# A matmul tower on eight cores: three of four weight splits moved from ahead of a drain to beside its first tiles

## Chip, cores and metric

The kernel runs on the 8 cores of one Trainium2 chip, 256 rows of the batch on each, with no traffic between the cores. The metric is device time in microseconds, that of the slowest core.

## What is computed

```python
def ref(x, ...):                       # x: 2048 x 1024, float32
    linear_out = x @ linear_w + linear_b
    deep_out = silu(x @ deep1_w + deep1_b)
    deep_out = silu(deep_out @ deep2_w + deep2_b)
    cross_term = x * (x @ cross_w.T) + cross_b
    cross_out = cross_term @ proj_w + proj_b
    combined = concatenate([linear_out, deep_out, cross_out], axis=-1)
    combined = (combined - bn_mean) * rsqrt(bn_var + 1e-3) * bn_gamma + bn_beta
    out = silu(combined @ out_w + out_b)          # out_w: 3072 x 1024
    return layernorm(out) * ln_gamma + ln_beta
```

All weight matrices but out_w are 1024 x 1024.

## The kernel before

The weights come as a stream of 64 chunks of 512 KB (128 x 1024), loaded by the SP queue into a ring of six raw buffers (w_raw). Each chunk is split into a high and a low part so that products keep float32 accuracy: ScalarE copies it to the rounded type (split_hi, L395), VectorE subtracts that copy from the raw chunk (split_lo, L496). Both parts go into a ring of six buffers, w_split. The load of chunk c waits until chunk c - 6 is split; the split of chunk c waits until TensorE has used chunk c - 6.

Five layers run in the order deep1, cross, deep2, proj, linear (K = 8 tiles of 128 features each, 40 tiles in all, t = 0 to 39). Tile t accumulates in PSUM bank t % 8. Its 8 steps are a matmul of the high weights with both halves of the activations (L279, 512 columns) and one of the low weights with the high half (L284, 256 columns). The first layer, deep1, is different: its eight chunks come as wide pieces (LEAD, split at L387 and L488), it fills all eight banks side by side, and its last two chunks complete the tiles one after the other. From tile 8 on, the first of cross, chunk t belongs to tile t alone. Tile t waits for chunk t's split and until tile t - 8 has been read out of its bank (wait_bank_read; for the first three layers by the addition at L514).

Each tile is drained by ScalarE and VectorE: ScalarE copies the part of the low activations out of the bank (tile_low, L416), VectorE adds the other half (tile_total, L514), ScalarE applies Silu (tile_value, L443) and copies the result to the rounded type (tile_hi, L455), VectorE subtracts for the low half (tile_lo, L547). A cross tile has a product with x on VectorE (L527) and an addition of its bias on ScalarE (L449) in place of the Silu.

The order on ScalarE and on VectorE is written out by hand. After the first layer's chunks, chunks K to FIRST_IN_LOOP - 1, which are 8 to 11, are split one after the other. Then a loop over the 40 tiles drains tile t and splits chunk t + AHEAD, with AHEAD = 5, beginning with chunk 12 at t = 7. Within a step ScalarE's order is: low part of tile t, high half of tile t - 1, split, Silu of tile t; VectorE's is: total of tile t, low half of tile t - 1, split, and for deep2 the normalization. Chunks past 44 are split after the loop. Then come the output matmul over 24 chunks and the layer norm. GpSimd's queue loads three rows (L641 to L643) once TensorE has finished the tile that uses chunk 9.

Of the kernel before, what the change touches and what calls it, by code (L numbers as in the profile page):

```python
# [20 lines left out]
K = D // P  # L21
# [4 lines left out]
OUTER = 6  # L26
# [5 lines left out]
RAW = 6  # L32
SPLIT = 6
AHEAD = SPLIT - 1

FIRST_IN_LOOP = SPLIT + OUTER
RING = 4
BN_EPS, LN_EPS = 1e-3, 1e-6

# [42 lines left out]
def rec_tower(nc, x_t, stream, params, rows, out):  # L82
    ctx = ExitStack()
    with ctx:  # L84
# [74 lines left out]
        def layer_of(t):  # L159
            return LAYERS[t // K], t % K  # L160
# [15 lines left out]
        def wait_chunk_used(eng, c):  # L176
            if c < OUTER:
                eng.wait_ge(chunk_done, c + 1)
            elif c < K:
                eng.wait_ge(first_layer_done, WIDE if c == OUTER else K)  # L180
            else:
                eng.wait_ge(chunk_done, OUTER + c - K + 1)

        def x_piece_of(k):
            return next(i for i, (lo, hi) in enumerate(X_PIECES) if lo <= k < hi)

        def lead(tensor, i):

            c, lo, hi = LEAD[i]
            return tensor[:, c % RAW, lo:hi]  # L190

        def x_with(i):

            blocks = {k for k, _ in lead_steps(LEAD[i])} - {k for p in LEAD[:i] for k, _ in lead_steps(p)}
            return sorted({x_piece_of(k) for k in blocks})
# [9 lines left out]
        def bn_column(layer, m):  # L205

            return ("linear", "deep2", "proj").index(layer) * K + m
# [32 lines left out]
        @block.sync  # L240
        def _(sp):
            def load_x(i):
                lo, hi = X_PIECES[i]
                sp.dma_start(x_raw[:, lo:hi, :], x_t[lo:hi].rearrange("k p r -> p k r")).then_inc(x_loaded[i], 16)  # L244

            def lead_source(i):

                c, lo, hi = LEAD[i]
                if c % 2:
                    pair = stream[WIDE + lo // (2 * P):WIDE + hi // (2 * P), :, c // 2 * 2 * P:(c // 2 + 1) * 2 * P]  # L250
                    return pair.rearrange("m p n -> p m n")
                return stream[c // 2, :, lo:hi]

            def lead_target(i):

                return lead(w_raw, i).rearrange("p (m n) -> p m n", n=2 * P) if LEAD[i][0] % 2 else lead(w_raw, i)

            for i, (c, _, _) in enumerate(LEAD):
                for piece in x_with(i):
                    load_x(piece)  # L260
                if c >= RAW:
                    sp.wait_ge(w_ready, split_count(c - RAW))
                sp.dma_start(lead_target(i), lead_source(i)).then_inc(lead_loaded[i], 16)  # L263
            for c in range(K, CHUNKS):

                sp.wait_ge(w_ready, split_count(c - RAW))
                sp.dma_start(w_raw[:, c % RAW, :], stream[c]).then_inc(w_loaded[c % RAW], 16)
            for i, (r, lo, hi) in enumerate(STORES):

                sp.wait_ge(y_final, i + 1)  # L270
                sp.dma_start(out[r * P:(r + 1) * P, lo:hi], y[:, r, lo:hi]).then_inc(y_stored, 16)
            sp.wait_ge(y_stored, 16 * len(STORES))
# [105 lines left out]
        @block.scalar  # L378
        def _(act):
            def split_x_hi(i):  # L380
                lo, hi = X_PIECES[i]
                act.wait_ge(x_loaded[i], 16)
                nc.scalar.activation(x_split[:, lo:hi, 0, :], x_raw[:, lo:hi, :], ACT.Copy).then_inc(x_hi, 1)

            def split_lead_hi(i):
                act.wait_ge(lead_loaded[i], 16)
                nc.scalar.activation(lead(w_split[:, :, 0, :], i), lead(w_raw, i), ACT.Copy).then_inc(w_hi, 1)  # L387

            def split_hi(c):
                if c >= CHUNKS:  # L390
                    return

                act.wait_ge(w_loaded[c % RAW], 16 * ((c - K) // RAW + 1))
                wait_chunk_used(act, c - SPLIT)
                nc.scalar.activation(w_split[:, c % SPLIT, 0, :], w_raw[:, c % RAW, :], ACT.Copy).then_inc(w_hi, 1)  # L395


            act.wait_ge(ones_ready, 1)
            nc.scalar.activation(table_warm[:, :], ones[:, 0:1], ACT.Silu)
            for i, (c, _, _) in enumerate(LEAD):  # L400
                for piece in x_with(i):
                    split_x_hi(piece)
                if c >= SPLIT:
                    wait_chunk_used(act, c - SPLIT)
                split_lead_hi(i)

            def tile_low(t):

                layer, m = layer_of(t)
                wait_tile(act, t)  # L410
                if t >= RING:

                    wait_bank_read(act, t - RING)
                low, part = lows[:, t % RING, :], bank[:, t % BANKS, R:2 * R]
                if layer in TOTALLED:
                    done = nc.scalar.activation(low, part, ACT.Copy)  # L416
                else:
                    at = bn_column(layer, m)

                    act.wait_ge(bn_ready, 1)  # L420
                    done = nc.scalar.activation(low, part, ACT.Identity, bias=shift[:, at:at + 1],  # L421
                                                scale=scale[:, at:at + 1])
                done.then_inc(low_ready, 1)

            def tile_value(t):

                layer, m = layer_of(t)
                if layer in ("deep1", "deep2"):
                    at = (DEEP1_B if layer == "deep1" else DEEP2_B) + m

                    act.wait_ge(total_ready, TOTALLED.index(layer) * K + m + 1)
                    if layer == "deep1":
                        act.wait_ge(prm_loaded, 16)
                        to = vals
                        if t >= RING:

                            act.wait_ge(act_ready, t - RING + 1)
                    else:
                        to = silu_out
                        if m >= RING:  # L440

                            act.wait_ge(norm_ready, norm_count(layer, m - RING))
                    nc.scalar.activation(to[:, t % RING, :], totals[:, t % RING, :], ACT.Silu,  # L443
                                         bias=prm[:, at:at + 1]).then_inc(silu_ready, 1)
                elif layer == "cross":
                    act.wait_ge(prod_ready, m + 1)

                    act.wait_ge(act_ready, t - RING + 1)
                    nc.scalar.activation(vals[:, t % RING, :], x_prod[:, t % RING, :], ACT.Identity,  # L449
                                         bias=prm[:, CROSS_B + m:CROSS_B + m + 1]).then_inc(cross_ready, 1)  # L450

            def tile_hi(t):
                layer, m = layer_of(t)
                wait_value(act, t)
                nc.scalar.activation(dest[layer][:, m, 0, :], vals[:, t % RING, :], ACT.Copy).then_inc(val_hi, 1)  # L455

            for c in range(K, FIRST_IN_LOOP):
                split_hi(c)
            for t in range(TILES):

                tile_low(t)
                if t:
                    tile_hi(t - 1)
                if t + AHEAD >= FIRST_IN_LOOP:
                    split_hi(t + AHEAD)
                tile_value(t)
            tile_hi(TILES - 1)
            for c in range(TILES + AHEAD, CHUNKS):
                split_hi(c)

            for i, piece in enumerate(Z_PIECES):
                r, lo, hi, _ = piece

                act.wait_ge(z_biased, i + 1)
                nc.scalar.activation(y[:, r, lo:hi], z_out(piece), ACT.Silu).then_inc(silu_z, 1)  # L475
# [3 lines left out]
        def _(dve):  # L479
# [11 lines left out]
            def split_lo(c):  # L491
                if c >= CHUNKS:
                    return

                dve.wait_ge(w_hi, split_count(c))
                nc.vector.tensor_tensor(w_split[:, c % SPLIT, 1, :], w_raw[:, c % RAW, :],  # L496
                                        w_split[:, c % SPLIT, 0, :].bitcast(F32), ALU.subtract).then_inc(w_ready, 1)
# [49 lines left out]
                nc.vector.tensor_tensor(dest[layer][:, m, 1, :], vals[:, t % RING, :],  # L547
                                        dest[layer][:, m, 0, :].bitcast(F32), ALU.subtract).then_inc(act_ready, 1)

            for c in range(K, FIRST_IN_LOOP):  # L550
                split_lo(c)
            for t in range(TILES):
                tile_total(t)
                if t:
                    tile_lo(t - 1)
                if t + AHEAD >= FIRST_IN_LOOP:
                    split_lo(t + AHEAD)
                tile_norm(t)
            tile_lo(TILES - 1)
            for c in range(TILES + AHEAD, CHUNKS):  # L560
# [133 lines left out]
```

## Time and profile before

| | us |
|---|---|
| median of 3 runs | 199.12 (198.71, 199.12, 200.55) |
| profiled execution, its own time | 201.52 |
| span of its slowest core (core 6) | 199.7 |
| spans of all cores | 196.8 to 199.7 |
| TensorE busy on core 6 (share of the span) | 186.5 (93%) |
| VectorE busy | 128.7 (64%) |
| ScalarE busy | 110.8 (55%) |
| GpSimd busy | 13.6 (7%) |

The span is the time from the first to the last instruction of one core; the execution's own time also holds what lies around the spans. In the rows below PE is TensorE, DVE is VectorE, ACT is ScalarE; a number in brackets is the idle time of the engine ahead of the row, with what ended it.

### The profile page before, as it was taken

What the parts mean: (1) busy time and instruction counts of PE and PEld (TensorE: products, weight loads), DVE (VectorE), ACT (ScalarE), POOL (GpSimd) and SP (SyncE); (2) the same over time, 40 slices, a digit from 0 to 9 for tenths busy, and PEclk for the clock granted to TensorE, in tenths of its full rate; (3) what the DMA queues carried; (4) which work ended last, traced back from release to release, by engine and by line L of the source; (5) the groups of instructions that cost most, each with busy time, mean ns of one, the idle gap of its engine ahead of it and who ended that gap; (6) DMA issues with size and microseconds to landing.
All of it is one profiled execution on the core that took longest, in us unless ns stands there. A gap on an engine that the chain in (4) does not pass through costs nothing.

```text
span 199.7 us, 2753 instructions; the slowest of 8 cores (196.8 to 199.7 us)
## 1 busy us (share of the span) xinstructions
PE 186.5 (93%) x1018; PEld 161.7 (81%) x1018; DVE 128.7 (64%) x191; ACT 110.8 (55%) x183; POOL 13.6 (7%) x24
## 2 busy tenths in 40 slices
PE   7499995999999999999999999999999999999950
PEld 7488884888888888888888888888888888888840
DVE  1265668669999787789677776854433444334784
ACT  3354666899888767786766667833344334421120
POOL 2381000030000000000000000000000000000311
PEclk9789999699999999999999999999999999999995
DMA  4999998839986856458866564698666670000023
GB/s 46 323 278 298 322 304 256 290 15 257 386 285 197 249 197 203 141 186 210 218 201 201 187 183 175 202 282 240 187 164 194 199 204 10 0 3 0 0 107 105
DMA packets 13357, 37.47 MB, mean 188 GB/s; under 512 B 1296, under 2 KB 5008, under 8 KB 13344
## 3 DMA queue, kind: packets, MB, share of 16 engines
q1 hardware_dynamic: 12880, 35.66, 58.5%
q0 software_dynamic: 464, 1.64, 3.8%
q8 instruction: 8, 0.13, 0.3%
q14 instruction: 5, 0.04, 0.1%
HBM read 36.25 MB, written 1.05 MB: 187 GB/s over the span
## 4 chain that ended last, share of the span: by engine, by line
PE 75%; DMA 11%; DVE 6%; SPq 2%; ACT 2%; issue 1%; POOL 1%; POOLq 1%; DVEq 0%
PE bank L279 31%; PE bank L284 15%; DMA w_raw<-stream 11%; PE bank L353 10%; PE bank L354 10%; PE bank L356 10%; DVE w_split L496 2%; SPq L263 1%; DVE stats L573 1%; DVE bank L566 1%; SPq L244 1%; POOLq L84 1%; POOL rstd L649 1%; ACT y L475 1%; DVE y L589 1%
## 5 line engine op out<-in xcount | busy, mean ns | idle before, releaser
L496 DVE TENSOR_TENSOR w_split<-w_raw,w_split 128x1024 fp32r<-128x1024 f32 x56 | 68.4, 1224 | 37.0 <-ACT w_split L395 36.9
L395 ACT ACTIVATE w_split<-w_raw 128x1024 fp32r<-128x1024 f32 x56 | 58.9, 1053 | 30.5 <-PE bank L356 29.2
L279 PE MATMUL bank<-x_split,w_split 128*128 128x512 f32 x192 | 65.3, 411 | 4.8 <-ACT w_split L387 2.6
L279 PEld LDWEIGHTS bank<-x_split,w_split 128*128 128x128 f32 x192 | 35.9, 196 | 12.2 <-ACT w_split L387 2.9
L284 PE MATMUL bank<-x_split,w_split 128*128 128x256 f32 x192 | 45.7, 286 | 0.0
L284 PEld LDWEIGHTS bank<-x_split,w_split 128*128 128x128 f32 x192 | 35.1, 195 | 2.4 <-DVE w_split L488 0.2
L279 PE MATMUL bank<-cross_split,w_split 128*128 128x512 f32 x64 | 22.0, 396 | 0.0
L279 PE MATMUL bank<-h_split,w_split 128*128 128x512 f32 x64 | 22.0, 396 | 0.0
L488 DVE TENSOR_TENSOR w_split<-w_raw,w_split 128x1024 fp32r<-128x1024 f32 (+2 forms) x11 | 10.3, 935 | 11.0 <-ACT w_split L387 10.9
L284 PE MATMUL bank<-h_split,w_split 128*128 128x256 f32 x64 | 16.5, 279 | 0.0
L284 PE MATMUL bank<-cross_split,w_split 128*128 128x256 f32 x64 | 16.5, 279 | 0.0
L421 ACT ACTIVATE lows<-bank,shift,scale 128x256 f32<-128x256 f32 x16 | 9.0, 561 | 12.7 <-PE bank L279 12.7
L387 ACT ACTIVATE w_split<-w_raw 128x1024 fp32r<-128x1024 f32 (+2 forms) x11 | 9.1, 826 | 10.7 <-DMA w_raw<-stream 10.5
L353 PE MATMUL bank<-w_split,h_split 128*128 128x512 f32 (+1 forms) x40 | 13.8, 347 | 0.0
L354 PE MATMUL bank<-w_split,h_split 128*128 128x512 f32 (+1 forms) x40 | 13.7, 347 | 0.0
L353 PE MATMUL bank<-w_split,proj_norm 128*128 128x512 f32 (+1 forms) x40 | 13.6, 349 | 0.0
L353 PE MATMUL bank<-w_split,deep_norm 128*128 128x512 f32 (+1 forms) x40 | 13.6, 349 | 0.0
L279 PEld LDWEIGHTS bank<-cross_split,w_split 128*128 128x128 f32 x64 | 11.5, 188 | 2.2
L279 PEld LDWEIGHTS bank<-h_split,w_split 128*128 128x128 f32 x64 | 11.5, 188 | 2.2
L354 PE MATMUL bank<-w_split,proj_norm 128*128 128x512 f32 (+1 forms) x40 | 13.2, 349 | 0.0
L354 PE MATMUL bank<-w_split,deep_norm 128*128 128x512 f32 (+1 forms) x40 | 13.2, 349 | 0.0
L356 PE MATMUL bank<-w_split,h_split 128*128 128x512 f32 (+1 forms) x40 | 12.9, 347 | 0.0
(64 smaller groups left out, 232.7 us busy)
## 6 DMA issues: line engine op xcount, KB each, us to landing
w_raw<-stream SPq DMA_DIRECT2D x62, 512.0 KB, 4.9
w_raw<-stream SPq DMA_DIRECT2D x3, 256.0 KB, 6.9
x_raw<-x_t SPq DMA_DIRECT2D x3, 256.0 KB, 10.8
out_bias<-rows POOLq DMA_DIRECT2D x1, 512.0 KB, 6.0
ln_gamma<-rows POOLq DMA_DIRECT2D x1, 512.0 KB, 7.7
ln_beta<-rows POOLq DMA_DIRECT2D x1, 512.0 KB, 10.2
out<-y SPq DMA_DIRECT2D x2, 256.0 KB, 2.1
out<-y SPq DMA_DIRECT2D x2, 192.0 KB, 1.9
```

Source lines behind the costliest of these rows:

```text
L84: with ctx:
L244: sp.dma_start(x_raw[:, lo:hi, :], x_t[lo:hi].rearrange("k p r -> p k r")).then_inc(x_loaded[i], 16)
L279: return nc.tensor.matmul(bank[:, b, :], w, act[:, k, :, :].rearrange("p h r -> p (h r)"), start=k == 0, stop=k == K - 1)
L284: return nc.tensor.matmul(bank[:, b, 0:R], w, act[:, k, 0, :], start=False, stop=False)
L353: nc.tensor.matmul(z_out(p), hi, w_hi_part[:, p[1]:p[2]], start=q == 0, stop=False)
L354: nc.tensor.matmul(z_out(p), hi, w_lo_part[:, p[1]:p[2]], start=False, stop=False)
L356: last = nc.tensor.matmul(z_out(p), lo, w_hi_part[:, p[1]:p[2]], start=False, stop=q == 3 * K - 1)
L387: nc.scalar.activation(lead(w_split[:, :, 0, :], i), lead(w_raw, i), ACT.Copy).then_inc(w_hi, 1)
L395: nc.scalar.activation(w_split[:, c % SPLIT, 0, :], w_raw[:, c % RAW, :], ACT.Copy).then_inc(w_hi, 1)
L421: done = nc.scalar.activation(low, part, ACT.Identity, bias=shift[:, at:at + 1], scale=scale[:, at:at + 1])
L488: nc.vector.tensor_tensor(lead(w_split[:, :, 1, :], i), lead(w_raw, i), lead(w_split[:, :, 0, :], i).bitcast(F32), ALU.subtract).then_inc( ...
L496: nc.vector.tensor_tensor(w_split[:, c % SPLIT, 1, :], w_raw[:, c % RAW, :], w_split[:, c % SPLIT, 0, :].bitcast(F32), ALU.subtract).then_ ...
```

## The change

Chunk 8 alone is still split ahead of the loop. Chunks 9, 10 and 11 are split within it, beside tiles 0, 1 and 2. Tiles 3 to 6 have no split beside them, and from tile 7 on chunk t + 5 is split, as before. Both engines' orders change in the same way; nothing else does.

```diff
-FIRST_IN_LOOP = SPLIT + OUTER
+        def split_with(t):
+            if t < SPLIT + OUTER - K - 1:
+                return K + 1 + t
+            return t + AHEAD if t + AHEAD >= SPLIT + OUTER else None
 # ScalarE
-            for c in range(K, FIRST_IN_LOOP):
-                split_hi(c)
+            split_hi(K)
             for t in range(TILES):
                 tile_low(t)
                 if t:
                     tile_hi(t - 1)
-                if t + AHEAD >= FIRST_IN_LOOP:
-                    split_hi(t + AHEAD)
+                if split_with(t) is not None:
+                    split_hi(split_with(t))
                 tile_value(t)
 # VectorE
-            for c in range(K, FIRST_IN_LOOP):
-                split_lo(c)
+            split_lo(K)
             for t in range(TILES):
                 tile_total(t)
                 if t:
                     tile_lo(t - 1)
-                if t + AHEAD >= FIRST_IN_LOOP:
-                    split_lo(t + AHEAD)
+                if split_with(t) is not None:
+                    split_lo(split_with(t))
                 tile_norm(t)
```

## Rows read from the trace of the kernel before

**Rows 1.** The cores, span and mean granted clock of four of them
```profile
core 0: 197.9 us, clock 0.987
...
core 4: 197.2 us, clock 0.981
core 5: 197.8 us, clock 0.978
core 6: 199.7 us, clock 0.973
```

**Rows 2.** Waits of TensorE on core 6, 28 to 190 us: total, times, longest
```profile
PE bank L279 <- DVE totals L514: 2.2, 1, 2.2
```

**Rows 3.** Timeline of TensorE, core 6: start us, us, engine, line, operation
```profile
26.79 0.40 PE L279 MATMUL bank<-x_split,w_split 128*128 128x512 f32 x1
...
31.74 0.40 PE L279 MATMUL bank<-x_split,w_split 128*128 128x512 f32 x1
34.32 0.47 PE L279 MATMUL bank<-x_split,w_split 128*128 128x512 f32 x1 [2.18 <-DVE totals L514]
...
41.29 0.63 PE L279 MATMUL bank<-x_split,w_split 128*128 128x512 f32 x2
...
46.88 0.62 PE L279 MATMUL bank<-x_split,w_split 128*128 128x512 f32 x2
```

**Rows 4.** Window 35 to 39 us, core 6: length, PE, PEld, DVE, ACT, POOL busy; clock; DMA
```profile
35.00:39.00 4.00, 4.00 (x16) 3.34 (x15) 2.45 (x7) 3.44 (x10) 0.00 (x0) 0.57 0.93 340
```

**Rows 5.** Timeline of TensorE at the seam, cores 0, 4 and 5 in turn
```profile
33.92 0.47 PE L279 MATMUL bank<-x_split,w_split 128*128 128x512 f32 x1 [1.64 <-DVE totals L514]
...
39.37 0.63 PE L279 MATMUL bank<-x_split,w_split 128*128 128x512 f32 x2
...
32.77 0.47 PE L279 MATMUL bank<-x_split,w_split 128*128 128x512 f32 x1 [0.61 <-DVE totals L514]
...
33.47 0.63 PE L279 MATMUL bank<-x_split,w_split 128*128 128x512 f32 x2
```

**Rows 6.** Timeline of ScalarE, core 6, 27 to 44 us
```profile
27.31 1.06 ACT L395 ACTIVATE w_split<-w_raw 128x1024 fp32r<-128x1024 f32 x1 [0.25 <-DMA w_raw<-stream]
29.06 1.06 ACT L395 ACTIVATE w_split<-w_raw 128x1024 fp32r<-128x1024 f32 x1 [0.69 <-DMA w_raw<-stream]
...
31.52 1.06 ACT L395 ACTIVATE w_split<-w_raw 128x1024 fp32r<-128x1024 f32 x1 [0.18 <-DMA w_raw<-stream]
32.48 0.37 ACT L416 ACTIVATE lows<-bank 128x256 f32<-128x256 f32 x1
34.20 0.51 ACT L443 ACTIVATE vals<-totals,prm 128x256 f32<-128x256 f32 x1 [1.35 <-DVE totals L514]
34.62 0.36 ACT L416 ACTIVATE lows<-bank 128x256 f32<-128x256 f32 x1
...
35.89 0.36 ACT L416 ACTIVATE lows<-bank 128x256 f32<-128x256 f32 x1
...
42.24 0.36 ACT L416 ACTIVATE lows<-bank 128x256 f32<-128x256 f32 x1
...
42.81 1.05 ACT L395 ACTIVATE w_split<-w_raw 128x1024 fp32r<-128x1024 f32 x1
...
44.16 0.37 ACT L416 ACTIVATE lows<-bank 128x256 f32<-128x256 f32 x1
```

**Rows 7.** Timeline of VectorE, core 6, 28 to 44 us
```profile
28.41 1.23 DVE L496 TENSOR_TENSOR w_split<-w_raw,w_split 128x1024 fp32r<-128x1024 f32 x1
30.16 3.68 DVE L496 TENSOR_TENSOR w_split<-w_raw,w_split 128x1024 fp32r<-128x1024 f32 x3 [0.52 <-ACT w_split L395]
33.75 0.42 DVE L514 TENSOR_TENSOR totals<-bank,lows 128x256 f32<-128x256 f32 x1
...
43.89 1.23 DVE L496 TENSOR_TENSOR w_split<-w_raw,w_split 128x1024 fp32r<-128x1024 f32 x1 [0.50 <-ACT w_split L395]
```

**Rows 8.** DMA issues: count, KB each, median us to landing
```profile
w_raw<-stream SPq DMA_DIRECT2D x62, 512.0 KB, 4.9
```

## The prediction

> **What bounds the kernel now.** I began with the spans of the cores, since the time is that of the slowest: core 6 takes 199.7 us, core 5 197.8, core 0 197.9, core 4 197.2 [rows 1]; the other four are no longer than core 0, and each of them has a wait like core 0's. The profiled execution took 201.52 us, so 1.8 us lie around the longest span; the median of the three runs shown is 199.12, which by the same 1.8 us stands for a span of 197.3. The profiled execution is thus 2.4 us slower than a usual one, and what it would gain is not what the median gains.
>
> Next the waits of TensorE on core 6. From 28 to 190 us there is one, at the seam between the first layer and the second: 2.2 us on the total of tile 0 (L514) [rows 2]. So each microsecond taken out at the seam is taken out of that core's span, as long as no new wait appears behind it.
>
> The timeline of TensorE says when [rows 3]. Tile 0 of the first layer is finished at 27.19 us (26.79 + 0.40), the last tile's final matmul starts at 31.74 and ends at 32.14, and tile 8, the first of the second layer, starts at 34.32. It writes bank 0, so it needs the total of tile 0 to have been read out. That bank was ready 5 us ahead of the engine that then waited for it.
>
> The granted clock tells of a second loss. After the 2.18 us of idleness on core 6 the clock is at 0.57 from 35 to 39 us [rows 4], a mixture of the levels 1.2 and 2.4 GHz. Core 0 had idled 1.64 us at this place; from the start of tile 8 to the border of tiles 9 and 10 it needs 39.37 - 33.92 = 5.45 us [rows 5]; core 6 needs 41.29 - 34.32 = 6.97 [rows 3]. The fall costs 1.5 us.
>
> Why is the total of tile 0 late? ScalarE's order: the splits of chunks 8 to 11 come first (27.31, 29.06, one more, 31.52), and only then the low part of tile 0, at 32.48 [rows 6]. VectorE does the same: its four subtractions run from 28.41 to 33.84, and the total starts at 33.75 [rows 7].
>
> **The change part by part, on core 6.** No instruction is added or removed, and no transfer. Three splits on ScalarE (1.06 us each) and three on VectorE (1.23 us each) move from ahead of the drain to between its tiles. The SP queue's loads of chunks 15 to 17 follow the VectorE halves of chunks 9 to 11, so two of them move.
>
> Tile 0: ScalarE issues its next instruction 0.96 us after a split (31.52 to 32.48), so the low part of tile 0 starts at 27.31 + 0.96 = 28.27; tile 0 has been done since 27.19. VectorE splits chunk 8 from 28.41 and is free at about 29.55; the total runs to 29.97. TensorE started 0.57 us after the total did (33.75 to 34.32), so tile 8 is allowed at 30.1, and chunk 8 is ready at 29.64. TensorE comes there at 31.96 (in a pair, 0.62 us against 0.40 for one, the second matmul starts 0.22 after the first). The wait of 2.18 us goes, all of it.
>
> Tiles 1 to 3: chunk 9's split stays at 29.06, where its load lands. The Silu of tile 0 follows at 30.02, the low part of tile 1 after 0.42 (34.20 to 34.62) at 30.44. A drain step with a split in it is on record, tile 7: 42.24 to 44.16, 1.92 us; a step without is 1.27 (34.62 to 35.89) [rows 6]. So the low parts of tiles 2 and 3 start at 32.36 and 34.28. Within such a step the split starts 1.35 us ahead of the next low part (42.81 against 44.16): chunk 10 at 31.0, chunk 11 at 32.9, both after their landing. VectorE follows 1.08 us behind ScalarE (42.81 to 43.89) [rows 6, 7] and takes 1.23: chunk 9 is ready at 31.4, chunk 10 at 33.3, chunk 11 at 35.2. TensorE wants them at 34.8, 37.6 and 40.4, since four tiles take 11.3 us (34.32 to 46.88, plus 0.22 to the border, less the 1.5 of the clock) [rows 3]. Chunk 11 is 1.4 us later than before, and has 5 us to spare.
>
> What is late next: chunk 12. It is split beside tile 7, behind the whole drain. VectorE takes the total of tile 3 when chunk 11 is done, 35.2; Silu 0.45 later (33.75 to 34.20), the low part of tile 4 at 36.0, of tile 7 three steps of 1.27 later at 39.9, chunk 12's split 0.57 on at 40.4, and its VectorE half from 41.5 to 42.7. TensorE comes to tile 12 at 31.96 + 11.3 = 43.2. So 0.5 us are left, where before there were 2.0 (45.12 against 47.10). From tile 13 on the slack grows: a step with a split takes 1.92, a product as long as a total (0.42) comes to it, and TensorE's tile takes 2.8 (41.29 to 46.88 for two). I take the cost as nothing, covered by these 0.5 us; without that cover each further 0.1 us in the three steps costs 0.1.
>
> The moved loads: chunk 17 is asked for at 35.2 instead of 33.8, lands a median 4.9 us later [rows 8], and is split beside tile 12, more than five tiles of TensorE further on. GpSimd's three loads of rows are started when tile 9 ends, so they move the 3.7 us ahead that are summed below; their data are wanted at the tail. Both cost nothing.
>
> The sum for core 6: 2.2 of wait and 1.5 of clock, 199.7 - 3.7 = 196.0. The bounds: below, the three steps take 3.58 each with nothing overlapping (the last rival); above, nothing more is to be had at this place than wait and clock. Core 5 has no wait at the seam: its matmuls go on at 33.47 with two in a row [rows 5]. It keeps 197.8. Core 0 goes to 197.9 - 1.64 = 196.3, core 4 to 197.2 - 0.61 = 196.6. So this execution would become 197.8 + 1.8 = 199.6, bounded by a core that the change does not touch.
>
> The Trainium skill ("TensorE: Matmul & The Clock Gate", section "Architectural detail: the array is 16× 32×32, not 1× 128×128") says that ScalarE and VectorE are strict FIFOs. That speaks against the change: the drain of tile 1 now stands behind chunk 9's landing. Here the row bears it out in kind: ScalarE was idle 0.69 us ahead of chunk 9's split and did nothing else meanwhile. By the rule a chunk 9 that lands another 0.69 us late gives 0.2 us of wait at tile 12; if other work could pass it, none.
>
> **From the execution to the median.** A usual run has no clock fall on its slowest core and a span of 197.3, so a tile 8 that starts near 33.3 on that core (core 0 takes 197.9 - 33.92 = 164.0 from there). Two ends: if its slowest core is like core 5, with a late first layer and no wait, the gain is about 0.1 (197.9 to 197.8 without core 6). If it is like core 0 and no other core is late, the slowest goes from 197.9 to 196.6, 1.3 us. Where the clock falls too, 1.5 more. Between 0.1 and 1.3, with some runs of the median that hold a fall, I take 0.9: 198.2 us.
>
> **The rivals.**
> *Another core sets the end anyway* (0.17): in nearly every run one of eight cores comes late out of the first layer and does not wait at the seam. Core 5 is such a one; against it, the other three cores of rows 1 do wait. Gain 0.1 to 0.4: 198.7 to 199.1.
> *The clock fall is common* (0.16): if the waits at the seam drop the clock of some core in most runs, the median before holds the 1.5 us as well and the gain is 2.2 to 3.7: 195.4 to 196.9. For it: 201.52 of the profiled execution, and 200.55 as the slowest run shown; against it: the median of 199.12 and core 0's 1.64 us without a fall.
> *The chunks come late behind the drain* (0.05), the case on the other side. If the splits do not overlap with the drain, a step is 1.27 + 1.08 + 1.23 = 3.58 instead of 1.92, three steps 5.0 us more, and chunk 12 is ready at 47.7 on core 6 against 43.2. A core like core 5, which gains nothing, comes to tile 12 at about 45.0 and gets chunk 12 at some 47.8: 2.8 us slower, 201.9 us. It decides once the three steps together take over 2.7 us more than worked out (0.5 of slack and 2.2 of wait). Tile 7's 1.92 speaks against it.
> *The change does not do what it says*: tile 8 still waits, for chunk 8's split. Its VectorE half ends at 29.64, 2.3 us ahead of TensorE; under 0.01, and counted with the first rival.
>
> **Chances.** The forecast has 0.62 (197.4 to 198.7, gains of 0.4 to 1.7), the rivals 0.17, 0.16 and 0.05. One per cent, about what a measurement of this kernel can tell from no change, is 2.0 us. Faster by over 1% is the clock case, 0.16, and 0.01 of the forecast's edge; slower by over 1% is the greater part of the late chunks, 0.04; within it 0.79. The range leaves out the deeper half of the clock case, the late chunks and a sliver of the others: 196.9 to 199.4.
>
> **What would show it.** TensorE's wait for L514 at the seam is gone on every core, and the clock stays at 1.0 from 32 to 40 us. The low part of tile 0 starts right behind the split of chunk 8; the low parts of tiles 1 to 3 are some 1.9 us apart, from tile 4 on 1.27. Chunk 12's VectorE half ends ahead of tile 12; a wait of L279 for the split at L496 near 43 us would prove the slack wrong. The cores' spans should fall by their former waits, and the one that had none should stay and be the slowest. It is wrong if the drain's steps take over 2 us, or if the slowest core of usual runs was one that waited and lost its clock.

## The result and the profile after

The changed kernel takes 198.08 us (median of 20 runs, 197.3 to 199.53), the kernel before 199.83 in the runs beside it (20 runs, 198.71 to 202.82). The ratio is 0.9923, 95% interval 0.9904 to 0.9942: 0.77% faster, 1.5 us. Medians take in every execution; ratios and mean spans leave out the few slow ones, in which one die runs over 1% longer at a lower clock or the time is over 1.5% above the fastest. The prediction was 198.2 us with a range of 196.9 to 199.4 and "within 1%" as the likeliest class.

The cores of the changed kernel's profiled execution (199.08 us in all), each with span and mean granted clock, answer to [rows 1]:

```profile
core 0: 195.9 us, clock 0.990
core 1: 193.9 us, clock 0.988
core 2: 197.3 us, clock 0.978
core 3: 195.4 us, clock 0.992
core 4: 195.3 us, clock 0.991
core 5: 195.0 us, clock 0.983
core 6: 194.0 us, clock 0.992
core 7: 197.2 us, clock 0.971
```

Two cores stand out at 197, the others are at 194 to 196. The waits of TensorE on the slowest, core 2 (total, times, longest), answer to [rows 2]:

```profile
PE bank L284 <- ACT w_split L392: 3.7, 3, 2.5
PE bank L302 <- DVE ones L503: 1.1, 1, 1.1
```

L284 is the matmul that was L279, L392 the split of the first layer's pieces. The wait for a total at the seam isn't there any more, on this core or on any of the other seven. What is left are waits inside the first layer. The stretches 10 to 20, 32 to 36 and 36 to 40 us of the same core (busy time of PE, PEld, DVE, ACT and POOL, then the clock, the DMA share and GB/s) answer to [rows 4]:

```profile
10.00:20.00 10.00, 7.53 (x35) 6.23 (x34) 5.31 (x7) 4.77 (x7) 2.09 (x8) 0.83 0.98 300
...
32.00:36.00 4.00, 4.00 (x25) 3.51 (x24) 3.62 (x6) 3.35 (x9) 0.00 (x0) 1.00 1.04 275
36.00:40.00 4.00, 4.00 (x24) 3.45 (x24) 2.29 (x7) 3.45 (x11) 0.65 (x1) 1.00 0.63 209
```

TensorE is busy through the seam, at a clock of 1.00. Its one fall is at 10 to 20 us, behind the wait of 2.5 us for a piece of weights, which the change doesn't touch.

The drain is best read on core 6, which has the least slack ahead of tile 12: 0.41 us, where the other seven have 1.5 to 2.0. Its ScalarE timeline (start, duration, line, operation, idle time ahead and its releaser) answers to [rows 6]; L400 is a split, L421 a low part:

```profile
25.60 1.06 ACT L400 ACTIVATE w_split<-w_raw 128x1024 fp32r<-128x1024 f32 x1
26.56 0.37 ACT L421 ACTIVATE lows<-bank 128x256 f32<-128x256 f32 x1
26.90 1.06 ACT L400 ACTIVATE w_split<-w_raw 128x1024 fp32r<-128x1024 f32 x1
28.29 0.51 ACT L448 ACTIVATE vals<-totals,prm 128x256 f32<-128x256 f32 x1 [0.32 <-DVE totals L518]
28.70 0.36 ACT L421 ACTIVATE lows<-bank 128x256 f32<-128x256 f32 x1
...
30.62 0.37 ACT L421 ACTIVATE lows<-bank 128x256 f32<-128x256 f32 x1
...
32.54 0.37 ACT L421 ACTIVATE lows<-bank 128x256 f32<-128x256 f32 x1
...
34.29 0.36 ACT L421 ACTIVATE lows<-bank 128x256 f32<-128x256 f32 x1
...
35.56 0.36 ACT L421 ACTIVATE lows<-bank 128x256 f32<-128x256 f32 x1
...
38.68 1.05 ACT L400 ACTIVATE w_split<-w_raw 128x1024 fp32r<-128x1024 f32 x1
```

VectorE's timeline there (as [rows 7]), the split of chunk 8, the total of tile 0 and the split of chunk 12:

```profile
26.69 1.23 DVE L500 TENSOR_TENSOR w_split<-w_raw,w_split 128x1024 fp32r<-128x1024 f32 x1
27.83 0.42 DVE L518 TENSOR_TENSOR totals<-bank,lows 128x256 f32<-128x256 f32 x1
...
39.76 1.22 DVE L500 TENSOR_TENSOR w_split<-w_raw,w_split 128x1024 fp32r<-128x1024 f32 x1 [0.50 <-ACT w_split L400]
```

And TensorE's, the pairs at the borders from the first layer to tile 8 and from tile 11 to tile 12 (as [rows 3]):

```profile
29.98 0.63 PE L284 MATMUL bank<-x_split,w_split 128*128 128x512 f32 x2
...
41.17 0.63 PE L284 MATMUL bank<-x_split,w_split 128*128 128x512 f32 x2
```

The low part of tile 0 starts 0.96 us behind the split of chunk 8 (on the two late cores, 2 and 7, it then waits 1.6 and 2.1 us for TensorE to finish tile 0); the next ones are at 28.70, 30.62 and 32.54, 1.92 us apart where a split stands between, then 1.75 and 1.27. The total of tile 0 is there at 28.25, and TensorE comes to tile 8 at 30.20 with no pause. Chunk 12 is ready at 40.98 (39.76 + 1.22), TensorE wants it at 41.39: 0.41 us of slack, and no wait.

### The profile page after: what moved, and what is told of

Its sections match the earlier page's. It is cut to its first block, busy times and chain, and to the rows that moved or that the text cites. A ratio compares the mean times of both kernels' runs of the same rounds, so it can differ in the third digit from the quotient of the medians.

```text
span 197.3 us, 2753 instructions; the slowest of 8 cores (193.9 to 197.3 us)
## 1 busy us (share of the span) xinstructions
PE 184.9 (94%) x1018; PEld 160.2 (81%) x1018; DVE 128.6 (65%) x191; ACT 110.4 (56%) x183; POOL 12.7 (6%) x24
## 4 chain that ended last, share of the span: by engine, by line
PE 84%; DMA 4%; DVE 3%; SPq 2%; ACT 1%; POOL 1%; issue 1%; POOLq 1%; DVEq 0%
PE bank L284 37%; PE bank L289 18%; PE bank L358 10%; PE bank L359 10%; PE bank L361 10%; DMA w_raw<-stream 4%; SPq L268 2%; DVE stats L576 1%; DVE bank L569 1%; POOLq L82 1%; POOL rstd L652 1%; ACT y L479 1%; DVE y L592 1%; SPq L249 1%; ACT w_split L392 1%
## 5 line engine op out<-in xcount | busy, mean ns | idle before, releaser
L400 ACT ACTIVATE w_split<-w_raw 128x1024 fp32r<-128x1024 f32 x56 | 58.9, 1054 | 30.3 <-PE bank L361 29.2
L284 PE MATMUL bank<-x_split,w_split 128*128 128x512 f32 x192 | 63.9, 406 | 3.7 <-ACT w_split L392 3.7
L289 PE MATMUL bank<-x_split,w_split 128*128 128x256 f32 x192 | 44.6, 280 | 0.0
L284 PEld LDWEIGHTS bank<-x_split,w_split 128*128 128x128 f32 x192 | 35.4, 194 | 11.1 <-ACT w_split L392 4.3
L289 PEld LDWEIGHTS bank<-x_split,w_split 128*128 128x128 f32 x192 | 33.9, 189 | 2.4 <-DVE w_split L492 0.3
L284 PE MATMUL bank<-h_split,w_split 128*128 128x512 f32 x64 | 22.0, 396 | 0.0
L284 PE MATMUL bank<-cross_split,w_split 128*128 128x512 f32 x64 | 22.0, 396 | 0.0
L284 PEld LDWEIGHTS bank<-h_split,w_split 128*128 128x128 f32 x64 | 11.5, 188 | 2.2
L284 PEld LDWEIGHTS bank<-cross_split,w_split 128*128 128x128 f32 x64 | 11.5, 188 | 2.2
L392 ACT ACTIVATE w_split<-w_raw 128x1024 fp32r<-128x1024 f32 (+2 forms) x11 | 9.1, 828 | 7.4 <-DMA w_raw<-stream 7.3
```

Of the source, the lines that this page charges most:

```text
L284: return nc.tensor.matmul(bank[:, b, :], w, act[:, k, :, :].rearrange("p h r -> p (h r)"), start=k == 0, stop=k == K - 1)
L289: return nc.tensor.matmul(bank[:, b, 0:R], w, act[:, k, 0, :], start=False, stop=False)
```

## The experiments

The theory: the seam's wait of TensorE goes, with the clock falls that some waits drew after them, and no new wait comes in. Its rivals: the order helps or costs through something else (chunks late behind the drain, the place of chunk 8), or the gain is one of clock falls alone. A ratio below is that to the kernel before run beside it on the same chip, with its 95% interval.

**The kernel before again, for the spans of its cores.** No edit.

> The kernel before, unchanged, for the spans and clocks of its cores over many executions. The theory (the wait at the seam goes and the rest stays) expects core spans that are longer than those of the changed kernel (mean 195.3 us over its executions) by the mean wait at the seam, some 1.3 us, and by little else: about 196.6 to 196.8, with a mean granted clock within 0.001 of the changed kernel's 0.988. The rival that clock falls at the seam are common expects 0.002 to 0.004 less clock (each fall costs about 1.5 us of time and 0.0075 of one core's mean clock) and a mean span of 197 or more.

199.45 us, ratio 0.9972 (0.9943 to 1.0002). This is the same program, so a single ratio is good to about 0.3%. The mean span of a core is 196.71 us over 12 executions, and 196.93 over the 32 of the kernel before beside it; the changed kernel's is 195.32 over 20. In its profile the waits at the seam on cores 0 to 7 are 0.6, 1.4, 1.7, 1.3, 2.2, 1.2, 0.2 and 1.3 us, mean 1.23. Mean clock: 0.9869 and 0.9859, against 0.9878. The 0.001 to 0.002 less is, by the expectation's price of a fall, 0.2 to 0.4 us of a core's span. So 1.23 of wait and about 0.3 of clock account for the 1.4 to 1.6 us. The wait of 2.2 us was the one with a fall, as the timeline and the windows of core 4 show, whose span of 198.8 us was the longest:

```profile
33.26 0.48 PE L279 MATMUL bank<-x_split,w_split 128*128 128x512 f32 x1 [2.21 <-DVE totals L514]
```

```profile
28.00:36.00 8.00, 5.79 (x27) 4.79 (x27) 6.00 (x9) 5.93 (x11) 0.00 (x0) 0.86 0.97 299
36.00:44.00 8.00, 8.00 (x44) 6.92 (x44) 4.94 (x12) 7.25 (x20) 1.70 (x3) 0.92 0.45 99
```

The length of a wait does not by itself tell whether a fall comes: on core 6 of this run a wait of 2.60 us in the first layer had none behind it.

The same accounts can be read core by core from the timelines, as means of the eight cores of each traced execution, in us (the first layer ends at the start of tile 8 less the wait ahead of it):

| | end of the first layer | wait at the seam | start of tile 8 to the end | span |
|---|---|---|---|---|
| kernel before | 32.02 | 1.31 | 164.26 | 197.59 |
| kernel before again | 31.29 | 1.23 | 164.19 | 196.71 |
| changed kernel | 31.66 | 0 | 163.85 | 195.51 |
| changed kernel again (below) | 31.14 | 0 | 163.98 | 195.12 |
| the wait put back (below) | 31.50 | 0.38 | 164.10 | 195.98 |

From the start of tile 8 every core of these five takes 163.8 to 164.4 us, except the two with a fall behind the seam, which take 165.4 and 165.5. The end of the first layer differs from execution to execution, and by no more between the kernels than within one. So hardly anything but the wait and its fall sets the kernels apart: what comes behind tile 8, the two cores with a fall left out, is under 0.3 us shorter in the mean with the changed order.

**Two chunks ahead of the drain**, 10 and 11 beside tiles 0 and 1.

```diff
-            split_hi(K)
+            for c in range(K, K + 2):
+                split_hi(c)
-            if t < SPLIT + OUTER - K - 1:
-                return K + 1 + t
+            if t < SPLIT + OUTER - K - 2:
+                return K + 2 + t
```

(VectorE's order likewise.)

> Chunks 8 and 9 are split ahead of the drain, 10 and 11 beside its first two tiles. The theory: the total of tile 0 comes one VectorE split (1.23 us) later than in the changed kernel, about when TensorE ends the first layer, so no wait of more than 0.3 us on most cores; time as the changed kernel, 197.5 to 198.8, 0.990 to 0.995 of the kernel before. The rival that the late chunks behind the drain cost something in the changed kernel expects this one to be faster than the changed kernel by 0.3 us or more, since chunk 12 comes 0.6 us earlier.

198.2 us, ratio 0.9913 (0.9881 to 0.9945), mean span 195.36, on the chip of the run above: the changed kernel's time. TensorE never waits at the seam. The expectation had chunk 12 the wrong way round, though. The drain starts a split later and saves only the difference of a step with a split and one without, so chunk 12 came later against TensorE, not earlier: its slack at tile 12 is 0.05 to 0.06 us on four of the cores and 0.4 in the mean, where the changed kernel has 1.6. On core 4 it is ready at 41.88, and TensorE waits some 0.2 us for it within the pair at the border to tile 12, which takes 0.92 us in place of 0.63:

```profile
40.65 1.23 DVE L501 TENSOR_TENSOR w_split<-w_raw,w_split 128x1024 fp32r<-128x1024 f32 x1 [0.50 <-ACT w_split L400]
...
41.52 0.92 PE L284 MATMUL bank<-x_split,w_split 128*128 128x512 f32 x2
```

So this run does not show what an earlier chunk 12 would bring. That the drain's length costs the changed kernel nothing is read from its own two traces: on none of the eight cores of either does TensorE wait for a split behind the seam, and the least slack at tile 12 is 0.41 us.

**Three chunks ahead**, 11 alone beside tile 0 (the same edit with 3).

> Chunks 8 to 10 are split ahead of the drain, 11 beside its first tile. The theory: one more VectorE split of 1.23 us ahead of the total of tile 0 gives back most of the wait: 0 to 1 us on a core, against 0 to 2.2 in the kernel before; time between the two, 198.3 to 199.4, ratio 0.994 to 0.998. The rival that the gain comes from clock falls alone expects nearly all of the gain kept (ratio about 0.992), since no wait reaches 2 us.

198.5 us, ratio 0.9935 (0.9906 to 0.9964), mean span 195.66. Only one core waits by the view of waits, core 5 with 0.2 us:

```profile
PE bank L284 <- DVE totals L519: 0.2, 1, 0.2
```

The time is where the expectation put it, but the waits are smaller: chunk 11 alone, the last to land and to be split, carried nearly all of them, by this one trace.

**The wait put back, the order as changed.** TensorE starts tile 8 after the total of tile 2.

```diff
-                wait_bank_read(pe, t - BANKS)
+                wait_bank_read(pe, 2 if t == K else t - BANKS)
```

> The changed kernel, but TensorE starts tile 8 only after the total of tile 2 (instead of tile 0), which puts a wait of about 1 to 2 us back at the seam and leaves the order of the splits as changed. The theory that the gain is this wait (and the clock that falls after it) expects the gain to be gone: 199.3 to 200.3, ratio 0.997 to 1.002. The rival that the order helps in another way (less contention, earlier loads, a later stall taken away) expects part of the gain to stay, a ratio of 0.995 or less.

199.27 us, ratio 0.9978 (0.9946 to 1.0009), mean span 196.28, which is 0.96 above the changed kernel's. The waits in its profile are 0 to 1.3 us, mean 0.38, smaller than expected; core 3 has the largest:

```profile
PE bank L284 <- DVE totals L518: 1.3, 1, 1.3
```

The order of the splits is the changed one, and most of the gain has gone. In the traced execution the mean span is 0.47 above the changed kernel's, most of it the 0.38 of wait; what made up the 0.96 over all executions was not traced. With the table above, where the order shortens hardly anything else, the gain is TensorE's wait, not the order as such.

**No chunk ahead of the drain**, 8 to 11 beside tiles 0 to 3 (the same edit with 0), run twice; the second time beside the changed kernel again.

> No chunk split ahead of the drain, a second time, now beside the changed kernel on one chip. If chunk 8's place does not matter, the two have the same ratio to the kernel before, within 0.003, whichever clock the chip grants; if it does, TensorE waits for chunk 8's split and this one is slower by 0.3 us or more.

> The changed kernel, unchanged, beside the run without any split ahead. On a chip whose granted clock is 1.0 from 20 to 44 us the theory (the seam's wait goes, some 1.3 us on the mean core and 1.5 us of the time) expects 197.5 to 198.8 and a ratio of 0.990 to 0.995. On a chip that grants 0.81 there, as in the runs of the four kernels before this one (the kernel before at 205.9 us), the first layer ends later, so less wait is there to be removed, and TensorE's idleness at the seam was followed by a clock of 1.0: there the theory that the two cancel expects 0.998 to 1.004, and the theory that the removed wait is gained in full expects 0.990 to 0.996.

The changed kernel: 198.61 us, ratio 0.9908 (0.9872 to 0.9945), the first result a second time. None ahead: 198.74 us, ratio 0.9915 (0.9887 to 0.9942). Mean spans 195.43 and 195.54. The kernel before has 197.32 on this chip, 1.9 us more; it was not traced there, so how much of this is wait and how much clock is open. With none ahead no core waits for the split of chunk 8 (L499 here) or at the seam. The one wait that is new lies in the first layer, at 26.41 us on core 4, for the split of a piece of that layer's weights:

```profile
PE bank L289 <- DVE w_split L491: 0.5, 1, 0.5
```

So chunk 8's place does not matter here. Between none and two chunks ahead no version is better than another by more than these runs can tell; none beats the changed kernel.

**Six runs that the chip's clock made hard to read.** The first run of none ahead, two of a longer hold at tile 8, two of a later chunk 12 and one of a longer warm-up fell on a chip that granted about 0.81 on all eight cores at the seam, and took the kernel before to 205.9 us, so they are compared only with one another.

> No chunk is split ahead of the drain: 8 to 11 go beside the first four tiles, each behind the low part or total of its tile. The theory that only the total of tile 0 and the split of chunk 8 set the start of tile 8 and that both are early expects the changed kernel's time, 197.5 to 198.8, ratio 0.990 to 0.995: the total of tile 0 comes near 27.8 us on a core like core 6, chunk 8 near 30.0, TensorE near 32. The rival that the place of chunk 8 matters expects a new wait for the split of chunk 8 (L500's place) on several cores and 0.3 us or more lost.

206.14 us, ratio 1.0033 (0.9996 to 1.0070): no gain on this chip, from a kernel that gained 0.85% on the other.

```diff
-                wait_bank_read(pe, t - BANKS)
+                wait_bank_read(pe, 3 if t == K else t - BANKS)
```

> The changed kernel with TensorE held at tile 8 until the total of tile 3 (instead of tile 0) is there. By the drain's steps that total comes some 1.4 us later than the total of tile 0 does in the kernel before, so the waits are those of before plus 1.4: about 2.5 to 2.7 us on the mean core. If a wait over 2 us is followed by a clock fall of 1.5 us here too, the mean span is 195.3 + 2.6 + 1.3 = 199.2 and the time some 202.0; if the wait alone costs time, 197.9 and 200.7. The granted clock from 28 to 44 us tells which: 0.9 or less on most cores, or 1.0.

206.84 us, ratio 1.0075 (1.0032 to 1.0118). The waits are 1.4 to 1.6 us, not 2.5: at this clock the first layer ends later, and ScalarE waits for tile 0. Windows of core 0, 20 to 28, 28 to 36 and 36 to 44 us, first held until the total of tile 3, then none ahead:

```profile
20.00:28.00 8.00, 8.00 (x43) 7.16 (x42) 5.92 (x7) 5.85 (x8) 0.00 (x0) 0.81 0.99 328
28.00:36.00 8.00, 6.60 (x34) 5.62 (x33) 6.91 (x13) 6.97 (x18) 0.00 (x0) 0.82 0.99 348
36.00:44.00 8.00, 8.00 (x48) 6.96 (x47) 6.40 (x14) 7.42 (x17) 1.70 (x3) 1.00 0.38 137
```

```profile
20.00:28.00 8.00, 8.00 (x44) 7.16 (x43) 4.28 (x4) 3.93 (x6) 0.00 (x0) 0.81 1.01 327
28.00:36.00 8.00, 8.00 (x42) 7.13 (x42) 7.33 (x12) 7.71 (x17) 0.00 (x0) 0.81 0.84 246
36.00:44.00 8.00, 8.00 (x44) 7.08 (x43) 5.93 (x13) 7.11 (x17) 1.69 (x3) 0.86 0.56 195
```

After the idle 1.4 us TensorE ran at 1.00, without them at 0.81 and then 0.86. Over all executions the wait of about 1.5 us lengthens the mean span by 0.9 against none ahead (203.41 against 202.50), but by 1.0 to 1.3 against the two runs of a later chunk 12 below (202.13 and 202.36), which have no wait at the seam either. That the clock gives part of the wait back in time is therefore not shown.

> TensorE held at tile 8 until the total of tile 3, a second time. On a chip that grants 1.0 from 20 to 44 us: waits of about 2.5 us on the mean core; if waits over 2 us are followed by a clock fall of some 1.5 us as in the kernel before, a mean span near 199.2, ratio 1.009 to 1.014 and granted clocks of 0.9 or less from 28 to 44 us on most cores; if the wait alone costs time, 197.9 and 1.002 to 1.006.

The same chip again: 207.31 us, ratio 1.006 (1.0025 to 1.0094), waits of 1.4 to 2.2 us. Two of the eight cores lost clock behind the wait here too: core 3 after 2.2 us (0.57 from 36 to 40 us) and core 6 after 1.8 (0.73 and 0.70 from 32 to 36 and 36 to 40). The other six were at 0.98 to 1.00 from 36 to 40 us.

```diff
-AHEAD = SPLIT - 1
+AHEAD = SPLIT - 2
```

> The changed kernel with chunk 12 split one tile later (beside tile 8, and every later chunk one tile later as well). The theory of 0.4 to 2.0 us of slack at tile 12 expects TensorE to wait up to 1 us for that split on the cores that left the first layer early, and nothing on the late ones, which set the time: a mean span longer by 0.1 to 0.4, a time within 0.4 us of the changed kernel's. The rival that the drain behind the seam is what bounds the changed kernel expects the full 1.3 us, 199.4.

> The changed kernel with chunk 12 (and each later one) split one tile later, a second time, for a chip that grants a clock of 1.0 from 20 to 44 us. By the slack of 0.4 to 2.0 us at tile 12, less 1.3: TensorE waits up to 1 us for the split there on the cores that left the first layer early, nothing on the late ones; ratio to the kernel before within 0.003 of the changed kernel's 0.992. The rival that the drain behind the seam bounds the changed kernel expects 1.3 us more, a ratio of 0.998.

205.7 and 205.87 us, ratios 0.9998 (0.9956 to 1.0039) and 0.9992 (0.9959 to 1.0026). At the lower clock TensorE comes to tile 12 later, so the slack in question wasn't tried where it is smallest; there it stands on the trace alone (0.41 us on core 6). The run with two chunks ahead, where 0.05 us were left on four cores, lost no time that could be measured.

```diff
-WARM = 9
+WARM = 13
```

> The changed kernel with 13 instead of 9 warming matmuls ahead of the first layer, some 1.75 us more of TensorE work in the wait for the first piece of weights (0.3 to 2.6 us on the cores). If what is left of the spread of the cores comes from clock falls after that wait, the mean clock rises by 0.001 or more and the time falls by 0.2 to 0.5 us; if it comes from when the pieces land, nothing changes or cores whose first piece lands early lose up to 1 us: 198.0 to 198.8.

205.4 us, ratio 0.9974 (0.9937 to 1.0011), mean clock 0.938 against 0.932 of the kernel before. Without the changed kernel beside it on that chip nothing follows.

## Why the prediction came out, and where it did not

*The wait goes, all of it.* Shown: on all eight cores of both profiles of the changed kernel, and by the table, in which hardly anything else differs. The run that put a wait back points the same way. The fall was put at 1.5 us; the two traced cores with one took 1.4 to 1.5 longer from tile 8 on than the others.

*The drain's steps.* 1.92 with a split, 1.27 without, and 1.75 after the last split, where the working had some 1.7 (34.28 to 36.0). The price of an interleaved step came from one row of before, tile 7's, and it held for the three new ones.

*Chunk 12 and the slack.* 0.5 us was worked out for core 6, 0.41 measured on core 6 of another execution. But the 2.0 us that it was set against were no usual slack: TensorE on core 6 came to tile 12 late because its clock had fallen. The other cores of that execution that waited had 0.4 to 0.5 us in the kernel before, so the change took no slack from them; in the changed kernel seven of eight have 1.5 to 2.0. The late-chunks rival is out: no core of the changed kernel waits for a late chunk.

*The FIFO.* The stall it was about, ScalarE behind chunk 9's landing, came on core 5 alone, 0.36 us. On core 6 chunk 9 had landed (its split starts at 26.90 without a pause). There the Silu of tile 0 was idle 0.32 us for its total, and the low part of tile 1 stood behind it; it cost TensorE nothing, in line with the price given (only what exceeds the slack at tile 12). That tile 1's low part still came where the working had it, 2.1 us behind tile 0's, is in part luck: another wait stood in the place of the landing.

*A late core would set the end.* Core 2 and core 7 do so in the profile, at 197.3 and 197.2 us. Both come late out of the first layer, at 33.3 and 33.4 us, core 2 by the 2.5 us of its wait there and the fall after it. Whether they would have waited at the seam before can't be read from this execution.

*From the execution to the median: this step failed in size.* It put the gain between 0.1 and 1.3 us and took 0.9; measured are 1.5 by the ratio, and 1.2 to 1.9 by its interval. The argument was that a core without a wait would swallow part of the gain in most runs. But the longest of eight spans fell by as much as the mean did: from 198.2 to 196.5, both means over executions, against 196.9 to 195.3 for the mean core. The premise that failed is "a usual run has no clock fall on its slowest core". In both traced executions of the kernel before the slowest core was the one that had waited longest at the seam, 2.2 us, with a fall behind it. Of its 32 executions beside the first experiments 17 have a core of 198 us or more, on 15 of these the slowest core has a mean clock of 0.982 or less, and the median of the 17 is 200.68 us; the other 15 have 199.18. Of the changed kernel's 20 none has such a core. That all 17 fell at the seam is not shown, since two executions alone were traced. But about half of the runs look like the rival in which the fall is common, given 0.16, and half like the forecast: against 198.08 the one half gains 2.6 us, the other 1.1, and the median lies between. The second half of the slip is the base: 199.12 was a median of three, and 20 runs give 199.83. A gain that was too small from a base that was too low met the measured 198.08 closely, which is luck; from the better base it would have said 198.9.

## What to carry to other kernels

Where an engine waits at the border of two stages, look for the instruction that the wait needs and for what stands ahead of it in its queue for no reason but order: here one split of a late chunk. An interleaved step is priced best from a step of the same kind that the trace already holds, and the slack of what is pushed back from the next use, on a core that no fall of the clock has slowed. On several cores, take a wait that most cores have as gained by the mean core, and ask for the spread over executions before letting one core without a wait cap it.

## What was not expected of the hardware

One chip of the three on record for these runs granted about 0.81 at the seam (28 to 36 us) on all eight cores, the other two 1.00 for the same kind of work. The Trainium skill ("TensorE: Matmul & The Clock Gate", section "Part 1: The HAM clock gate") tells of a peak-current limit at 13/16 of the clock, 0.8125, once three cores of a die run dense matmuls, and says to budget for it. The 0.81 agrees on that chip at the seam, though from 44 to 180 us its cores were at 0.93 to 0.98 in the mean; on the others eight cores of dense matmuls ran at 1.00 from 44 to 180 us. On that chip none ahead brought nothing (1.0033) while it brought 0.85% elsewhere. Why is not shown: the first layer also ends later there (32.6 us in the mean with none ahead, against 31.5), which leaves less to wait for, and the kernel before was not traced on that chip.
